# A GNN and mixture-of-experts layer on one core: VectorE's per-quad turns, part of its row work and the storing of expert results rearranged

### Which function is being tuned?

```python
xn = layernorm(x)
agg = segment_sum(xn[src], dst, N) / maximum(degree, 1)
z = concatenate([xn, agg], -1) @ gnn_w
x = x + z / norm(z, axis=-1) + gnn_b
h = layernorm(x)
probs = softmax(h @ gate_w + gate_b)
idx, prb = argmax(probs), max(probs)
pos = running_count_of(idx) - 1          # place of the row in its expert's list
kept = pos < 977                         # capacity
y = relu(h_e @ w1[e] + b1[e]) @ w2[e] + b2[e]
out = x + nan_to_num(y * prb * kept)
```

### Which lines change?

VectorE's `add` of one visit and the `select` for the next quad become one step (`turn`), which comes ahead of the other work. The row work is put in other places: `route` finds the largest logit without the softmax and no longer waits for ScalarE's exponent; `choose` runs beside `new_row`; the gather indices, the copy to `sent`, the steps after the square root of the row norm, and the scaling of the second bias go to ScalarE. Results of the gather stage (41 of them, the first of no use) go by a SyncE DMA to the list `res_d`; POOL reads them back into seven buffers and scatters them in the late stage (`replays`), 10 ahead of its first dispatch and 12, 12 and 6 behind the last three.

```diff
+KEPT = TRIPS - C0
+NRB = 7
+REPLAYS = (10, 22, 34, KEPT - 1)
...
+    res_d = nc.dram_tensor("res_d", (KEPT * P, ROW), FP32, kind="Internal").ap()
...
+            def keep_result(t):
+                sp.wait_ge(res_ready, chunks(t))
+                sp.dma_start(res_d[ds((t - C0) * P, P), :], ys[:, :]).then_inc(res_kept, 16)
...
-                if not isinstance(t, int):
-                    sp.wait_ge(res_out, 16 * chunks(t))
+                if kept:
+                    sp.wait_ge(res_kept, 16 * chunks(t))
+                elif not isinstance(t, int):
+                    sp.wait_ge(res_out, 16 * (chunks(t) - KEPT))
                 sp.dma_start(ys[:, :], disp_d[ds(first, P), :]).then_inc(ys_in, 16)
...
+            def load_replay(r):
+                s, use = r % NRB, r // NRB
+                if use:
+                    pool.wait_ge(replay_out[s], 16 * use)
+                pool.dma_start(rbuf[:, s, :], res_d[(r + 1) * P:(r + 2) * P, :]).then_inc(replay_in[s], 16)
+
+            def replay(r):
+                s, use = r % NRB, r // NRB
+                pool.wait_ge(replay_in[s], 16 * (use + 1))
+                pool.sem_inc(pool_turn, 1)
+                pool.indirect_dma_start(
+                    out[:, :], bass.IndirectOffsetOnAxis(ap=rbuf[:, s, C_NODE:C_NODE + 1].bitcast(I32), axis=0),
+                    rbuf[:, s, 0:D], None, bounds_check=N - 1, oob_is_err=False).then_inc(replay_out[s], 16)
+
+            def replays(part):
+                for r in range(REPLAYS[part - 1] if part else 0, REPLAYS[part]):
+                    replay(r)
+                    if 2 <= r and r - 2 + NRB < KEPT - 1:
+                        load_replay(r - 2 + NRB)
...
-                scatters(t)
+                scatters(t, chunk=False)
...
+            pool.wait_ge(ring_free, 2 * TQ + NQ * TQ)
+            pool.wait_ge(res_kept, 16 * KEPT)
+            for r in range(NRB):
+                load_replay(r)
+            replays(0)
...
-            scatters(pool.snap(t_reg), rows=LAST)
-            pool.reg_add(t_reg, t_reg, 1)
+            for part, rows in ((1, P), (2, P), (3, LAST)):
+                scatters(pool.snap(t_reg), rows=rows)
+                pool.reg_add(t_reg, t_reg, 1)
+                replays(part)
...
+            def gather_rows(t, half):
+                act.activation(idx[:, half * 2 * TQ:(half + 1) * 2 * TQ].rearrange("p (q j) -> p q j", j=TQ),
+                               src_t[:, ds(t * QS + half * 2, 2), :], ACT.Copy).then_inc(idx_ready, 1)
...
+            def out_bias(c):
+                act.wait_ge(ys_in, 32 * c)
+                act.activation(b2_b[:, :], b2_b[:, :], ACT.Identity, scale=ys[:, C_GATE:C_GATE + 1]
+                               ).then_inc(bias_ready, 1)
...
+                act.activation(sent[:, :], row[:, :], ACT.Copy).then_inc(exp_ready, 1)
...
+            def turn(t, k):
+
+                lo, hi = ends_of[k % 2]
+                dve.reg_mov(b, lo)
+                with dve.While(lambda: dve.snap(b) < dve.snap(hi)):
...
+                    dve.wait_ge(visit_done, dve.snap(n) + 2)
                     select(q, (k + 1) % 2, to)
                     add((k + 1) % 2, dve.snap(pending, min_val=0, max_val=NB - 1))
...
+                dve.drain()
+                if k == 0:
+                    dve.wait_ge(cat_ready, t + 1)
                 dve.wait_ge(visit_done, dve.snap(n) + 2)
                 add((k + 1) % 2, dve.snap(pending, min_val=0, max_val=NB - 1))
...
+                select(dve.snap(t * QS + k + 1, min_val=0, max_val=NQ), (k + 1) % 2,
+                       dve.snap(ends_of[(k + 1) % 2][1], min_val=0, max_val=NB - 1))
...
             def route(t):
...
-                    dve.wait_ge(exp_ready, t + 1)
-                    dve.reciprocal(sm[:, 18:19], sm[:, 17:18])
...
+                    dve.scalar_tensor_tensor(out=g8[:, 3, :], in0=g8[:, 0, :], scalar=sm[:, 16:17],
+                                             in1=rev9[:, :], op0=ALU.is_equal, op1=ALU.mult)
...
             def finish_row(t):
...
+                    dve.wait_ge(exp_ready, t + 1)
+                    dve.reciprocal(sent[:, C_GATE:C_GATE + 1], sm[:, 17:18])
...
                 if quads:
-                    dve.load(next_regs, qtab[0:1, ds(t * QS + QS, QS), :])
-                    dve.wait_ge(cat_ready, t + 1)
-                    add_last(t, 0)
-                    select_quad(t, 1)
-                chains(route(t) if prev else [], choose(t, whole=prev) if chunk else [],
-                       send_copy(t) if prev else [])
...
+                    turn(t, 0)
+                    chains(route(t))
+                    turn(t, 1)
+                    if chunk:
+                        chains(result(t, node))
+                    turn(t, 2)
+                    chains(new_row(t, known), choose(t) if chunk else [], [nothing] + finish_row(t))
+                    turn(t, 3)
+                    chains(prepare_node(t + 1, next_known), normalise_row(t))
```

More of the change, by code:

```diff
@@ L234, in gnn_moe_layer @@
         res_out = sem("res_out")
+        res_kept = sem("res_kept")
+        replay_in = [sem(f"replay_in{s}") for s in range(NRB)]
+        replay_out = [sem(f"replay_out{s}") for s in range(NRB)]
         block = ctx.enter_context(nc.Block())
@@ L375, in _ @@
             with sp.Fori(C0, TRIPS) as t:
-                trip(t)
+                trip(t, kept=True)
             sp.load([last], ends[0:1, 0:1])
@@ L455, in gather @@
             def gather(t, k, j):
-                if j == 0:
-                    pool.wait_ge(idx_ready, t * QS + (k + 1))
+                if j == 0 and k % 2 == 0:
+                    pool.wait_ge(idx_ready, t * 2 + (k // 2 + 1))
                 pool.wait_ge(ring_free, (t * QS + k) * TQ + j + 1)
@@ L524, in _ @@
             results(pool.snap(t_reg))
-            pool.wait_ge(res_out, 16 * (pool.snap(t_reg) - C0 + 1))
+            pool.wait_ge(res_out, 16 * (pool.snap(t_reg) - C0 + 1 - KEPT))
+            for s in range(NRB):
+                pool.wait_ge(replay_out[s], 16 * len(range(s, KEPT - 1, NRB)))
         @block.scalar
@@ L615, in row_norm, with hidden, relus @@
                 act.drain()
[L616 to L622, removed]
+                rsqrt_start(sm[:, 2:3], sm[:, 0:1], sm[:, 1:2])
+                act.drain()
+                act.activation(sm[:, 3:4], sm[:, 0:1], ACT.Identity, scale=sm[:, 2:3])
+                act.drain()
+                act.activation(sm[:, 4:5], sm[:, 3:4], ACT.Identity, scale=sm[:, 2:3])
+                act.drain()
+                act.activation(sm[:, 5:6], sm[:, 4:5], ACT.Identity, scale=-0.5, bias=half3[:, :])
+                act.drain()
+                act.activation(sm[:, 6:7], sm[:, 5:6], ACT.Identity, scale=sm[:, 2:3]).then_inc(norm_ready, 1)
+            def hidden(c, h):
+                act.wait_ge(hid_ps, 2 * c - 1 + h)
+                act.activation(hid[:, h * 512:(h + 1) * 512], ps_h[:, h * 512:(h + 1) * 512],
+                               ACT.Copy).then_inc(hid_ready, 1)
+            def relus(c, e):
                 for h in range(2):
@@ L654, in trip @@
                 if chunk:
-                    hidden(c, e)
+                    hidden(c, 0)
+                act.wait_ge(count_ps, t + 1)
+                gather_rows(t + 1, 0)
+                if chunk:
+                    hidden(c, 1)
+                    relus(c, e)
                 next_row(t)
-            with act.Fori(0, C0) as t:
+                prepare_node(t + 1, next_known)
+            prepare_node(0)
+            trip(0, chunk=False)
+            with act.Fori(1, C0) as t:
                 trip(t, chunk=False)
@@ L713, in _ @@
             pe.reg_mov(n, 0)
-            regs = [pe.alloc_register(f"quad_blocks{i}") for i in range(2 * QS)]
-            next_regs = [pe.alloc_register(f"next_quad_blocks{i}") for i in range(2 * QS)]
+            ends_of = [pe.alloc_register("first_block"), pe.alloc_register("last_block")]
             code = [pe.alloc_register(m) for m in ("chunk_row", "chunk_expert")]
@@ L757, in load_expert, with load_quad @@
                     expert.append(pe.snap(code[1], min_val=0, max_val=EX - 1))
[L759 to L765, removed]
+                def load_quad(k):
+                    pe.load(ends_of, qtab[0:1, ds(t * QS + k, 1), :])
                 def cat_transposes():
@@ L1171, in send_copy, with new_row, s0, s1 @@
-            def send_copy(t):
-                def copy():
-                    if not isinstance(t, int):
-                        dve.wait_ge(disp_out, 16 * t)
-                    dve.tensor_copy(sent[:, :], row[:, :])
-                return [nothing, copy]
+            def new_row(t, known):
+                def s0():
+                    dve.wait_ge(norm_ready, t + 1)
+                    dve.wait_ge(exp_ready, t + 1)
+                    dve.wait_ge(x1_out, 16 * (t + 1))
+                    dve.scalar_tensor_tensor(out=row[:, 0:D], in0=ps_a[:, 0:KD, :].rearrange("p k d -> p (k d)"),
```

(79 more changed lines are left out.)

207 lines of the change are left out of this document (89 added, 118 removed).

### What does the profiler show before the change?

One profiled execution on the slowest core, in us unless ns is written; L12 is line 12 of the kernel. 1 busy time (PEld: TensorE's weight loads), 2 busy tenths in 40 slices (PEclk: granted clock), 3 DMA queues, 4 the chain that ended last, 5 costly groups with the idle time before them and its releaser, 6 DMA issues.

```text
span 1645.7 us, 29269 instructions
## 1 busy us (share of the span) xinstructions
PE 1229.3 (75%) x4989; PEld 893.2 (54%) x4990; DVE 863.8 (52%) x3856; ACT 460.8 (28%) x1360; POOL 889.8 (54%) x931
## 2 busy tenths in 40 slices
PE   1266665887887878878788778887877788887786
PEld 0145444655565655655556556555555565665454
DVE  8544444554554555555455555554555545556543
ACT  3311111222222322222222322222222222224442
POOL 2365666666555665566656656566566655562100
PEclk9987887899898998999989988899899987999999
DMA  7757576333333342333323333333233332331111
GB/s 241 228 179 233 179 240 176 97 95 113 93 109 98 100 114 86 98 108 96 107 86 92 103 90 100 90 90 103 87 97 93 90 102 84 91 102 50 40 43 38
DMA packets 113601, 183.38 MB, mean 111 GB/s; under 512 B 21419, under 2 KB 84448, under 8 KB 113584
## 3 DMA queue, kind: packets, MB, share of 16 engines
q0 software_dynamic: 43328, 109.52, 22.6%
q1 hardware_dynamic: 70256, 73.69, 15.1%
HBM read 155.29 MB, written 35.83 MB: 116 GB/s over the span
## 4 chain that ended last, share of the span: by engine, by line
PE 36%; DVE 17%; issue 16%; DVEq 12%; another core or an unknown queue 11%; ACT 5%; DMA 2%; ACTq 1%; SPq 0%; POOL 0%; POOLq 0%
PE ps_q L726 14%; PE ps_a L783 8%; PE ps_h L792 6%; PE ps_b L811 5%; DVEq L1108 2%; DVE sel L1037 2%; DVE acc L1046 1%; DVEq L1301 1%; DVE cat L1288 1%; ACT cat_t L648 1%; DVE cat L1282 1%; DVE ys L1292 1%; DVEq L1064 1%; DVEq L894 1%
## 5 line engine op out<-in xcount | busy, mean ns | idle before, releaser
L461 POOL DMA_INDIRECT ring<-xn_d,idx x784 | 767.6, 979 | 586.0 <-PE ps_q L726 298.2
L726 PE MATMUL ps_q<-ring,sel 128*128 128x257 f32 x1952 | 624.5, 432 | 207.3 <-DVE sel L1037 120.7
L726 PEld LDWEIGHTS ps_q<-ring,sel 128*128 128x128 f32 x1952 | 379.0, 211 | 343.8 <-issue 260.2
L1037 DVE SCALAR_TENSOR_TENSOR sel<-lane,block,dst_t 128x512 f32<-128x512 bf16 x245 | 184.2, 752 | 193.1 <-issue 132.6
L811 PE MATMUL ps_b<-w_sb,hid_t 128*128 x832 | 214.7, 387 | 18.9 <-ACT hid_t L626 8.8
L792 PE MATMUL ps_h<-w_sb,hid_t 128*128 x416 | 204.8, 620 | 6.2 <-ACT hid_t L594 6.2
L1046 DVE TENSOR_TENSOR acc<-acc,ps_q 128x257 f32 x245 | 103.2, 421 | 201.2 <-issue 172.9
L783 PE MATMUL ps_a<-gw_sb,cat_t 128*128 128x256 f32 x416 | 160.6, 527 | 51.3 <-ACT cat_t L648 43.7
L811 PEld LDWEIGHTS ps_b<-w_sb,hid_t 128*128 128x128 f32 x832 | 154.0, 190 | 52.3 <-issue 33.2
L783 PEld LDWEIGHTS ps_a<-gw_sb,cat_t 128*128 128x128 f32 x416 | 107.8, 268 | 87.5 <-ACT cat_t L648 57.4
L792 PEld LDWEIGHTS ps_h<-w_sb,hid_t 128*128 128x128 f32 x416 | 80.3, 203 | 71.6 <-issue 67.4
(11 more groups left out here) (194 smaller groups left out, 1262.7 us busy)
## 6 DMA issues: line engine op xcount, KB each, us to landing
w_sb<-in_L_ffn_w SPq DMA_DIRECT2D x32, 512.0 KB
ring<-xn_d,idx POOLq DMA_INDIRECT x784
disp_d<-hid SPq DMA_DIRECT2D x8, 1040.0 KB
xs<-disp_d SPq DMA_DIRECT2D x53, 130.0 KB
ys<-disp_d SPq DMA_DIRECT2D x53, 130.0 KB
b_b<-in_L_ffn_b SPq DMA_DIRECT2D x53, 128.0 KB
xb<-in_x SPq DMA_DIRECT2D x51, 128.0 KB
out<-row SPq DMA_DIRECT2D x51, 128.0 KB
```

Of the source, the lines that this page charges most:

```text
L461: pool.indirect_dma_start(ring[:, (k % 2) * TQ + j, 0:D], None, xn_d[:, :], bass.IndirectOffsetOnAxis(ap=idx[:, k * TQ + j:k * TQ + j + 1] ...
L726: mm = pe.matmul(ps[:, 0:AW], sel[:, s, j, :], ring[:, (k % 2) * TQ + j, 0:AW], start=(j == 0), stop=(j == TQ - 1), skip_group_check=True)
L1037: dve.scalar_tensor_tensor(out=sel[:, s, :, :], in0=lane[:, :].rearrange("p (j m) -> p j m", j=1).to_broadcast((P, TQ, P)), scalar=block0[ ...
```

### How long did it take before?

| quantity | value |
|---|---|
| the profiled execution's own time | 1647.44 us |
| its span | 1645.7 us |
| TensorE's mean granted clock | 0.898 of full |
| busy share of the span: TensorE, VectorE, ScalarE, POOL | 75%, 52%, 28%, 54% |
| TensorE busy from 430 to 1480 us (41 trips less the first few: gathers and experts) | 841.48 us of 1050 |
| TensorE busy from 1480 to 1646 us (late stage) | 125.67 us of 166 |
| VectorE busy in the same two stretches | 552.68 and 84.58 us |
| POOL busy in the same two stretches | 628.28 and 23.43 us |
| gathers: number, mean of one on POOL | 784, 979 ns |
| chain that ended last: TensorE, VectorE, issue, VectorE's sequencer | 36%, 17%, 16%, 12% |

### Did it help?

Slower: a run takes 8.2% more time than it did.

| | kernel before | changed kernel |
|---|---|---|
| median time | 1653.43 us (10 runs, 1642.29 to 1661.83) | 1809.25 us (10 runs, 1777.49 to 1820.12) |
| ratio, with its 95% interval | | 1.0823 (1.0753 to 1.0892) |
| the profiled execution: time, span | 1647.44, 1645.7 us | 1798.84, 1797.1 us |
| last gather issued at | 1487.0 us | 1609.5 us |
| from there to the end of the span | 158.7 us | 187.6 us |

The kernel became 8% slower. Executions of a kernel fall into a faster and a slower state; the ratio compares the faster ones alone, the medians are of all. Of the 151 us between the two spans 122.5 lie ahead of the last gather, where 75 us were to be won, and 29 behind it, where 20 were to be lost.

The account below looks back on a forecast made before the run. The prediction took TensorE's gather-stage waits for VectorE, delayed by row work, as the time to win. From 1647 us it subtracted 75 and added 20 for the late stage: about 1592 us, range 1535 to 1645.

Parts of the forecast that it names:

- 75 us were to be won: Gather stage: 70 us gained from 430 to 1480 us, 12 us in earlier trips, a few given back by ScalarE.
- 20 were to be lost: Late stage: replays and their loads delay dispatches, late results and the next chunk's loads; after some slack, about 20 us lost.
- What bounds the kernel: Gather stage: TensorE busy 841 of 1050 us; half its idle time there ends with VectorE, late through row work.
- 105 us: Gather stage, TensorE's waits for VectorE: 78.9 us for the selection matrix and 26.2 us for the addition.
- VectorE's waits of 48.3 us for ScalarE's exponent: Row work on VectorE: the change takes this 48.3 us wait out of the route chain.
- the rest of the waits would only shrink: Gather stage, 430 to 1480 us: 70 us counted as gained, with part of the 105 us staying.
- the two-block wait: A quad over two blocks must await the preceding visit before its second matrix is built; part of 105 us stays.
- The late stage: Forty replays at 1.3 us take 52 us of POOL's queue, their loads as much again; about 20 us lost.
- 2.6 us for a replay with its load: POOL's queue in the late stage: 1.3 us a replay, its load estimated at about as much.
- The stretches between dispatches: POOL has 16.0 and 14.3 us idle there; ten to twelve replays with loads need 25 to 30 us.
- POOL's saved scatter: Gather stage: frees 1.3 us a trip of POOL's queue, counted as nothing because POOL mostly waits for TensorE.
- The strongest way to the other side: Late stage loses about 60 us, two-block waits keep all but 45 us of the gain: about 1662 us; slower 0.15.

### Why was the prediction wrong?

It said 1592 us and faster; the kernel took 1809.25 us. Ratio to before 1.0823, interval 1.0753 to 1.0892.

**What bounds the kernel: right.** The forecast read TensorE's waits for VectorE as what could be won in the gather stage. It had 105 us of them; that sum was read from 500 us on, and from 430 us, as labelled, it is 112.7. The waits that it named did go: with the changed order the gaps ahead of the first three quads of a trip fell by about 134 us in all (51.7 to 4.2, 75.1 to none, 11.2 to none), and VectorE's waits of 48.3 us for ScalarE's exponent vanished. With `choose` alone put back, the gathers ended 60 us earlier than in the kernel before, where the forecast had 75.

**The step that failed: that the rest of the waits would only shrink.** The forecast said that a quad over two blocks still has to wait for the visit ahead of it, "so part of the 105 us stays". That is, of the 105 us that TensorE waited for VectorE's selections and additions it left some 35 standing, and took the two-block wait as a remainder of the old one. But the change lays a new stretch of work into it. Before, both matrices of a split fourth quad were built directly behind the add of an earlier visit, ahead of the new node row. Now the fourth turn stands behind one chain of three pieces of row work (`new_row`, `choose`, `finish_row`), and its length is set by the ten steps of `choose`, each closed by a drain. In 44 of 49 trips that turn builds the first matrix of the fourth quad, so TensorE waits for the whole chain. The gap ahead of that quad went from 0.94 to 8.26 us, from 41.3 to 363.4 us in all: 322 us lost against the 134 gained. The diff has this order in its lines; I costed the work that leaves VectorE and did not follow what the fourth turn now stands behind.

**Main cause, shown.** `choose` on the path of the fourth turn, where its drains turned slow. With `choose` alone put back beside `route` the kernel took 1615.22 us in place of 1809.25, the gap fell to 3.31 us and the slow drains from 195 to 7 us. With ten steps of empty work in the place that it left, the kernel took 1772.50 us (the kernel before beside it 1619.53) and the gap was 8.13 us again, so it is the steps at that place and not their result. The two edited kernels ran once each, but they differ by 157 us, and the first from the changed kernel by 194; the runs of any one kernel here lie within 48 us.

**What the 322 us are made of.** With `choose` put back, `new_row` and `finish_row` still stand ahead of the fourth turn, and the gaps come to 146 us in all: 105 more than before. The other 217 us came with `choose`. The steps from the new row to the end of `choose` take 4.5 us in a trip with quick drains and 10.7 us in a stalled one, and the difference is in the drains of the last steps, 1 to 2.6 us each. Without POOL's gathers in those trips, in the same order of work, the slow drains fell from 195 us to 0.7 us and the gaps to 162.8 us in all (3.70 each). So slow drains account for about 200 us, as an estimate (363.4 less 162.8), since that run lacks the gathers' traffic as well. Why the drains turn slow at that place is open: the gathers are needed for it, but with `choose` put back they ran all the same and the drains were quick.

**What it was not.** The store of the node rows, which starts just ahead of the slow drains, has no part in it: without it the kernel took 1808.54 us with 193 us of slow drains. The list of results has none that shows: without it the stall was the same (8.71 us). And turning the order round is no cure: with the fourth turn ahead of the chain the gap fell to 1.38 us and the drains to 5 us, but the kernel took 1817.09 us. TensorE then waited 136.8 us ahead of the expert's second product, for a buffer that the chain's `finish_row` had still to read, and its busy time was 65 us longer.

**The late stage: mechanism right, size a little low.** Forecast 20 us lost, measured 29 us from the last gather to the end by the two traces (158.7 and 187.6 us). With the results scattered by POOL in each trip as before, that stretch took 165.1 us, so 22 of the 29 us are the list's. The forecast had 2.6 us for a replay with its load; it took 1.88 us. The stretches between dispatches were filled, as said.

**POOL's saved scatter counted as nothing: right under this stall.** Without the list, with POOL scattering in each trip, the trips took 33.2 us in the middle and 32.9 in the mean, with it 34.1 and 32.7: no difference that counts. Whether it would count without the stall was not measured.

**The strongest way to the other side** was sought in the late stage, with a loss of 60 us there. The loss was in the gather stage, 122.5 us by the time of the last gather, and the sentence did not look there.

The sum of the gather stage closes to a few microseconds. TensorE's waits ahead of the visits grew by 180 us (170.9 to 350.8), its wait for the copy of `cat`, 39.3 us, went, and its idle time in all rose by 143 us. Its busy time fell by 19.5 us, and the end was later by 122.5.

### What carries over to other kernels?

When work is moved off one wait, list for every consumer what now stands directly ahead of it in program order on the engine that feeds it, and time the drains of that stretch as well as its operations: a chain whose operations take 0.15 to 0.5 us each came to 4.5 us with quick drains and to 10.7 us with slow drains. A long chain of tiny dependent steps belongs where nobody waits for what stands behind it: with `choose` beside the routing the kernel took 1615.22 us, with the same steps ahead of the fourth turn 1809.25. And where VectorE and TensorE wait for each other in a ring, one swap of order can move the stall rather than end it (1817.09 us with the fourth turn first); look at who reads the buffers of the piece that is put off.

### What did the runs show of the hardware?

A drain usually ended 0.03 us behind VectorE's last operation. Nearly all the slow drains stand where POOL issues indirect DMAs back to back (0.95 us each, 0.30 us between). I count from the fourth of an unbroken run to 2 us behind the run's end, from 210 to 1600 us. In the changed kernel 128 of the 559 drains in these stretches were slow, with 191.7 of the 195 us, the longest 2.6 us; outside them 4 of 704. With the gathers left out, one slow drain with 0.7 us is left in the whole trace, ahead of the trips without gathers.

But such runs are not enough. With `choose` put back there are 118 such stretches in place of 96, and 9 of the 604 drains in them were slow, with 6 us; with the fourth turn ahead of the chain there are 107, and 4 of 446 were slow, with 5 us. What else it takes is open.

In one trip in which TensorE stalled for 10.31 us the slow drains began at the fourth gather of an unbroken run of seven, and ended 1.7 us after the last instruction of the run; in another, in which POOL paused for 2.86 us in the run, there were none. SyncE's plain register instructions go slow in the same stretch: their records show about 0.70 us for one in place of about 0.05. SyncE's timeline of the stalled trip (start us, us, instruction) shows it from outside, 4.05 us from the store to the next load:

```profile
1418.29 0.35 SPq L366 DMA_DIRECT2D out<-row  x1
1422.34 0.70 SPq L331 DMA_DIRECT2D xb<-in_x  x1
```

In the other trip it is 1.01 us:

```profile
1517.49 0.36 SPq L366 DMA_DIRECT2D out<-row  x1
1518.50 0.33 SPq L331 DMA_DIRECT2D xb<-in_x  x1
```

The Trainium skill, "VectorE: DVE Perf Modes", section "The DRAIN you can't avoid", says that the profile shows behind every VectorE operation a drain of roughly the operation's duration less 266 ns; by that, as an estimate, an operation of 0.15 us leaves none. The drains counted here are ones that the program asks for, whose duration the page does not give; the trace agrees for most of them (0.03 us), not for the slow drains.

How the gathers reach VectorE's and SyncE's instructions is open. The DMA engines are not full (share 0.33 from 210 to 1612 us). The queue that the profile calls "instruction" moved 17 packets in the changed kernel, and as many with `choose` put back and without the gathers, so it does not go with the slow drains. Nor do SyncE's slow register instructions: 125 of its moves, sums and branches are over 0.3 us in the changed kernel and 26 without the gathers, but 166 with `choose` put back, where the drains were quick. The kernel before has 168 of them and 102 of VectorE's (5 in the changed kernel), but only 36 us of slow drains. I take it that the slow stretches fell on other instructions there, ones that nobody waited for; no run shows it.
